# Values of four query tiles in one burst, and the wrapped key tile as two whole-width matmuls

### What does this kernel compute?

```python
content = einsum('bhld,bhmd->bhlm', q, k)
rel_k = einsum('bhld,lmd->bhlm', q, Ek[rel])
rel_q = einsum('bhmd,lmd->bhlm', k, Eq[rel])
logits = (content + rel_k + rel_q + pos_pos) * scale
attn = softmax(logits, axis=-1)
out = einsum('bhlm,bhmd->bhld', attn, v) + einsum('bhlm,lmd->bhld', attn, Ev[rel])
```

### What was edited?

All 40 matmuls of a quad are issued at its fourth step. The wrapped tile becomes two matmuls of full width that accumulate in one region: the second half of each operand tile is a padding of zeros, so each adds only its own 64 rows. kb gets a padding of 64 columns, and GpSimd clears it and the padding of the extra rows once at the start.

```diff
-        kb, qb = sb("kb", [KX, NH0, S], BF16), sb("qb", [KX, NH0, S], BF16)
+        kb, qb = sb("kb", [KX, NH0, S + PAD], BF16), sb("qb", [KX, NH0, S], BF16)
...
+                    ends = (1, kb[:, s0, S - PAD:S + PAD]), (0, ka[:, par, j, 0:2 * PAD])
                     for at in range(first, last_place):
-                        p0, c0 = 0, col + (at - first) * P
-                        for base, key, count in spans(t, key_tile(t, at)):
-                            last = t_.matmul(to[p0:p0 + count, c0:c0 + P], keys[base][:, key:key + count], queries[base], start=True, stop=True)
-                            p0 += count
+                        c0, u = col + (at - first) * P, key_tile(t, at)
+                        tiles = ends if u == WRAP else [(base, keys[base][:, key:key + P]) for base, key, _ in spans(t, u)]
+                        for m, (base, tile) in enumerate(tiles):
+                            last = t_.matmul(to[:, c0:c0 + P], tile, queries[base], start=m == 0, stop=m == len(tiles) - 1)
...
-                over = lambda keys, rows: [(what, c) for what in keys for c in rows]
-                first_rows, last_row, all_rows = range(QD - 1), (QD - 1,), range(QD)
-                quad_parts = (over((0, 1, 2), first_rows), over((3, 4), first_rows) + over((0, 1, 2, 3, 4), last_row),
-                              over((5, 6, 7), all_rows), over(("near", "nearA"), all_rows))
+                quad_parts = (), (), (), (0, 1, 2, 3, 4, 5, 6, 7, "near", "nearA")
...
-                    if at == 0:
+                    if 0 in quad_parts[at]:
                         ge(pe, out_ready, q)
                         if q % 2 == 0:
                             pe.wait_ge(val_in[hd % 2], 16 * (hd // 2 + 1))
-                        pe.wait_ge(tpx_read, QD * (q + 1) - 1)
-                        pe.wait_ge(tpy_read, QD * (q + 1) - 1)
-                    if at == QD - 1:
+                        pe.wait_ge(tpx_read, QD * (q + 1))
+                        pe.wait_ge(tpy_read, QD * (q + 1))
+                    if "near" in quad_parts[at]:
                         pe.wait_ge(near_read, q + 1)
                         pe.wait_ge(nearA_ready, q + 1)
-                    if at == 1:
-                        pe.wait_ge(tpx_read, QD * (q + 1))
-                        pe.wait_ge(tpy_read, QD * (q + 1))
-                    for what, c in quad_parts[at]:
+                    for what, c in [(what, c) for what in quad_parts[at] for c in range(QD)]:
...
+                p.memset(kb[0:KR, :, S:S + PAD], 0.0)
                 p.memset(ka[ONES:KX], 1.0)
+                p.memset(kb[ONES:KX], 1.0)
                 pool.drain()
-                p.memset(kb[ONES:KX], 1.0).then_inc(rows_set, 1)
+                p.memset(kb[ONES:KX, :, S:S + PAD], 0.0)
+                p.memset(ka[ONES:KX, :, :, 0:PAD], 0.0).then_inc(rows_set, 1)
```

More of the change, by code:

```diff
@@ L360, in load_b @@
                     for dst, op in ((qb, OP_Q), (kb, OP_K)):
-                        load_slots(dst[:, hd % NH0], opnd_b, op, hd, b_in[hd % NH0])
+                        load_slots(dst[:, hd % NH0, 0:S], opnd_b, op, hd, b_in[hd % NH0])
                 def load_vals(hd):
@@ L589, in scores @@
                     queries = qa[0:KR, par, j, row], qb[0:KR, s0, row]
-                    keys = ka[0:KR, par, j, PAD:PAD + S], kb[0:KR, s0]
+                    keys = ka[0:KR, par, j, PAD:PAD + S], kb[0:KR, s0, 0:S]
                     if half:
@@ L607, in far @@
                     queries = qa[:, par, j, row], qb[:, s0, row]
-                    keys = ka[:, par, j, PAD:PAD + S], kb[:, s0]
+                    keys = ka[:, par, j, PAD:PAD + S], kb[:, s0, 0:S]
+                    ends = (1, kb[:, s0, S - PAD:S + PAD]), (0, ka[:, par, j, 0:2 * PAD])
                     for at in range(first, last_place):
-                        p0, c0 = 0, col + (at - first) * P
-                        for base, key, count in spans(t, key_tile(t, at)):
-                            last = t_.matmul(to[p0:p0 + count, c0:c0 + P], keys[base][:, key:key + count], queries[base], start=True, stop=True)
-                            p0 += count
+                        c0, u = col + (at - first) * P, key_tile(t, at)
+                        tiles = ends if u == WRAP else [(base, keys[base][:, key:key + P]) for base, key, _ in spans(t, u)]
+                        for m, (base, tile) in enumerate(tiles):
+                            last = t_.matmul(to[:, c0:c0 + P], tile, queries[base], start=m == 0, stop=m == len(tiles) - 1)
                     return last
```

### Where does the old version spend its time?

One profiled execution on the slowest core, in us unless ns is written; L12 is line 12 of the kernel. 1 busy time (PEld: TensorE's weight loads), 2 busy tenths in 40 slices (PEclk: granted clock), 3 DMA queues, 4 the chain that ended last, 5 costly groups with the idle time before them and its releaser, 6 DMA issues.

```text
span 635.6 us, 17055 instructions; the slowest of 8 cores (620.0 to 635.6 us)
## 1 busy us (share of the span) xinstructions
PE 513.7 (81%) x6358; PEld 400.8 (63%) x6358; DVE 373.4 (59%) x1100; ACT 294.8 (46%) x705; POOL 190.5 (30%) x296
## 2 busy tenths in 40 slices
PE   0899463473969999849899999849799999999466
PEld 0576451242658887637688887638688887777344
DVE  4698381962636777735446668526366666667325
ACT  0223310541635556525445556426355566677433
POOL 8111170630403324113033133313131333155311
PEclk9878657556979999879889999869699999999879
DMA  8468886365854245569553445768634423467942
GB/s 234 134 209 258 228 146 192 125 177 184 265 156 138 87 142 164 171 207 302 178 159 111 136 132 146 226 190 259 215 98 138 135 81 116 133 173 122 62 119 76
DMA packets 104408, 103.65 MB, mean 163 GB/s; under 512 B 7948, under 2 KB 87711, under 8 KB 102280
## 3 DMA queue, kind: packets, MB, share of 16 engines
q1 hardware_dynamic: 102792, 99.42, 53.6%
q0 software_dynamic: 1536, 3.15, 4.5%
HBM read 63.56 MB, written 40.03 MB: 163 GB/s over the span
## 4 chain that ended last, share of the span: by engine, by line
PE 46%; DMA 30%; SPq 10%; DVE 7%; issue 3%; ACT 2%; POOL 0%; DVEq 0%; POOLq 0%; ACTq 0%
DMA prow<-prob 12%; PE po L661 11%; PE pk L568 7%; SPq L345 6%; DMA skew<-qlin 6%; PE lg L599 5%; PE tpx L612 4%; PE tpy L628 4%; PE aux L698 3%; PE aux L706 3%; DMA vals_d<-vb 3%; PE tpy L612 2%; PE aux L684 2%; DMA opnd_a<-lo 2%; SPq L445 2%
## 5 line engine op out<-in xcount | busy, mean ns | idle before, releaser
L943 ACT ACTIVATE probT<-tpx 128x512 f32<-128x512 f32 x128 | 77.1, 602 | 143.9 <-PE tpx L612 142.6
L1282 DVE TENSOR_REDUCE least<-lg 128x1 f32<-128x512 f32 x128 | 88.0, 688 | 55.7 <-PE lg L599 55.6
L661 PE MATMUL po<-probT,vals 128*18 128x128 f32 x2048 | 104.5, 289 | 0.0
L1315 DVE TENSOR_REDUCE least<-lg 128x1 f32<-128x256 f32 (+1 forms) x128 | 54.9, 429 | 66.6 <-PE lg L599 65.7
L1024 POOL TENSOR_SCALAR mfull<-nmax 128x4 f32<-128x4 f32 x32 | 7.9, 247 | 265.0 <-DVE nmax L1322 264.9
L955 ACT ACTIVATE prob<-lg,nmax 128x256 f32<-128x256 f32 x128 | 60.4, 472 | 57.4 <-DVE nmax L1322 43.8
L661 PEld LDWEIGHTS po<-probT,vals 128*18 128x18 f32 x2048 | 71.0, 102 | 17.7 <-issue 7.0
L568 PE MATMUL pk<-ka,tabk 99*128 99x32 bf16 x896 | 60.8, 234 | 18.5 <-DVE band L1085 9.6
L599 PE MATMUL lg<-ka,qa 96*128 96x128 bf16 (+5 forms) x288 | 72.3, 278 | 1.0 <-DVE least L1282 0.8
L568 PEld LDWEIGHTS pk<-ka,tabk 99*128 99x128 bf16 x896 | 55.4, 116 | 22.0 <-issue 16.0
L599 PE MATMUL lg<-kb,qb 96*128 96x384 bf16 (+2 forms) x224 | 66.6, 315 | 0.0
(11 more groups left out here) (186 smaller groups left out, 966.5 us busy)
## 6 DMA issues: line engine op xcount, KB each, us to landing
band<-skew SPq DMA_DIRECT2D x16, 1024.0 KB, 7.6
prow<-prob SPq DMA_DIRECT2D x96, 128.0 KB, 2.7
near<-prow SPq DMA_DIRECT2D x64, 128.0 KB, 3.7
wi<-in_wi SPq DMA_DIRECT2D x16, 512.0 KB, 5.6
xn<-in_wo SPq DMA_DIRECT2D x16, 512.0 KB, 5.6
skew<-qlin SPq DMA_DIRECT2D x14, 512.0 KB, 6.8
prow<-prob SPq DMA_DIRECT2D x32, 96.0 KB, 4.5
vals_d<-vb SPq DMA_DIRECT2D x1, 2160.0 KB, 18.0
```

The source lines that it names most:

```text
L661: last = t_.matmul(po[CG * c:CG * c + VW, 0:P], table, probs, start=what == 0, stop=what == "nearA")
L943: a.activation(places(NT // 2, NT), tpx[:], ACT.Exp, scale=-1.0).then_inc(tpx_read, 1)
L1282: v.tensor_reduce(found[:, 0:1], bank(far_bank(n)), AX.X, ALU.min).then_inc(far_least, 1)
L1315: v.tensor_reduce(found[:, 1:2], yb[:, end:], AX.X, ALU.min)
```

### How long did it take before?

| | before |
|---|---|
| median of 3 runs | 635.77 us |
| profiled execution: its time / span of the slowest core | 637.53 / 635.6 us |
| PE busy | 513.7 us (81%), 6358 matmuls |
| DVE busy | 373.4 us (59%) |
| ACT busy | 294.8 us (46%) |
| L661, values from probT | 104.5 us busy, 2048 records |
| granted clock of the slowest core | 0.867 |

### What happened to the run time?

The edit cost 2.3% of the run time.

The changed kernel took 653.92 us (median of 10 runs); the kernel before, run beside it, 640.14 us. The ratio is 1.0233, with a 95% interval of 1.0199 to 1.0266: slower by 2.3%, where 618 us was forecast. Ratios leave out the executions in which four of the eight cores ran longer at a lower clock, so they differ a little from the quotient of the medians. The profiled execution took 656.04 us.

The account below looks back on a forecast made before the run. TensorE, in program order, was taken to hold 46% of the chain, DMA 40%. Values 23 us and wrapped tile 14 us save 37 us of TensorE; 57% gives 21 us, less 3 us: 618 us, range 604 to 632.

Parts of the forecast that it names:

- The fourth strip is free, so a quad costs 2.64 us in place of 3.35: Value matmuls on TensorE: four strips cost as much as three, saving 0.7 us in each of 32 quads, 23 us.
- Five whole-width matmuls take 0.28 us in place of 0.45: Wrapped tile: 0.17 us less in 64 of 128 steps, perhaps 0.1 us in 32 more, 14 us of TensorE.
- 57% of TensorE's saved time reaches the end: Whole kernel: TensorE's 46% of the chain against 81% busy turns 37 us saved into 21 us.
- VectorE setting the pace of the light steps only near the end: Near the end, VectorE limits how far the three steps without values shrink; 3 us taken off the gain.
- The strongest way to the other side: Burst holds back scores, starving VectorE and ScalarE; quads lose 29 us against 14 gained, near 651 us; slower by over 2%: 0.07.

### Why was the prediction wrong?

The main cause: putting all 40 value matmuls of a quad into one step takes them out of the three others, where they had covered the time in which TensorE would have waited for VectorE. With the matmuls and the whole-width tile unchanged, and only dealt over three steps as 12, 12 and 16, the kernel took 629.32 us where the kernel before took 642.1 beside it (ratio 0.9783), against a ratio of 1.0233 in one burst. That difference, 4.5% or 29 us, is what the burst costs; with the burst kept for the first 24 quads alone some 22 us of it remained, with the burst kept for the last 8 alone some 7.

- "The fourth strip is free, so a quad costs 2.64 us in place of 3.35" was right, even cautious: at the full clock the burst took 2.31 us, and the busy time of the probT values on the slowest core fell from 104.5 to 85.8 us although much of it ran at the low clock. The Trainium skill, "TensorEngine Tiling (Array Packing)", section "When to Use Tiling", gives 4x column tiling for a stationary operand of 32 columns. The trace before agrees for the 18 columns here, with 18 records on three strips in 0.77 us and 24 on four in 0.78.
- "Five whole-width matmuls take 0.28 us in place of 0.45" was right to the hundredth. The same page, section "Key Properties", says that a change of tiling mode drains TensorE. The traces fit it, without showing the drain itself: two half-width records with three whole ones took 0.45 us, four whole ones alone 0.23. Only what it is worth at the end was put too high: 57% of 14 us is 8 us, and with the whole-width tile alone the ratio was 0.9924, about 5 us.
- "57% of TensorE's saved time reaches the end" is the step that failed. It turned 37 us of saved TensorE time into a gain of 21, and 18 after 3 us were taken off. It took the share of TensorE in the chain, 46%, as if the work could be moved between steps without changing who waits. Much the same saving (2.56 us a quad in place of 2.31) dealt over three steps gave 14 us, near the 18 that the sum had; in one burst the kernel lost 14.
- The prediction allowed for VectorE setting the pace of the light steps only near the end, and took 3 us off. It happened in the body. On the slowest core, TensorE waited for VectorE's band work in 22 places in place of 3 (16.5 us in place of 9.6), and for the normalised output 30 times, 14.4 us, where the kernel before has no such wait. Most of these gaps lasted 0.4 to 0.7 us. The waits for the band are not what tells the burst from the dealt-out kernel, which has 17.5 us of them in 15 places and is the fastest; the waits for the normalised output are, 0.9 us in one place there.
- The clock was left out of the sum altogether, and it is most of the loss against the kernel before, and a little under half of the 29 us against the dealt-out kernel. It fell from a mean of 0.96 to 0.80 between 165 and 235 us. With matmuls added in the gaps, whose results nobody reads, it rose to 0.98 and 2.0% of the time, 13 us, came back, with the burst still in one piece and the ratio at 1.0029. That rules out that the dense burst lowers the clock. What the filled kernel still lacks against the dealt-out one, 1.0029 against 0.9783, should be the waits that are now filled and not removed, the fill that overshoots them, and the end; these were not measured apart.
- The end was judged too lightly. The last three quads took 26.9 us in place of 22.9, and 20.6 when dealt out. The likely reason, argued and not tested, is that a burst at the fourth step leaves a whole quad to be done after the last probabilities. Besides, in the bursts after 550 us, cores 4 to 7 stalled after some 40 records (9 to 15 us of waits on "issue" on L657 in all, none on cores 0 to 3). What that stall costs at the end is less than it looks: in the changed kernel cores 4 to 7 took 8.8 us longer than cores 0 to 3 in the mean, and 5.3 us longer in the kernel before, run beside the experiments. The parts of the 7 us at the end were not measured apart.
- The strongest way to the other side, with its 651 us, named the right first cause (the scores held back, VectorE starving, the light steps unable to shrink) and came within 3 us of the 653.92 measured. It deserved more than 7%, but its sum came out close by luck: it charged the waits behind VectorE with 29 us and had no term for the clock, which in fact took the 13 us that the added matmuls gave back.

What stays open is how exactly the gaps have to lie for the clock to fall. The amount of idle time alone does not say it: between 165 and 235 us TensorE was busy for 62.2 us of 70 in the changed kernel and 61.4 in the dealt-out one (means of the cores), at clocks of 0.80 and 0.93. The length of the waits does not say it either. In that stretch, the slowest core of the changed kernel (clock 0.76):

```profile
PE pk L568 <- DVE band L1084: 3.3, 5, 0.7
PE tpx L615 <- DVE acc L1273: 2.0, 4, 0.6
```

The slowest core of the kernel dealt out over three steps (clock 0.90):

```profile
PE pk L568 <- DVE band L1084: 8.3, 5, 6.2
```

Core 5 of the same kernel (clock 0.95):

```profile
PE pk L568 <- DVE band L1084: 3.8, 8, 0.7
```

The first has nine short waits, the second one long wait and four short ones, and the third eight waits as short as the first. What core 5 lacks is the waits for the normalised output, which in the changed kernel fall between two waits for the band, 2.0 us after one and 1.6 us before the next. Whether the gaps must follow each other this closely was not tested.

### What carries over to other kernels?

When an engine is nearly full, its filler work is a resource: before gathering it into one burst, look at what each of the other steps will wait for without it. Group matmuls only as far as the strips can be filled side by side (here four), and leave the groups spread over the steps; dealt as 12, 12 and 16 the same saving was worth 2.2%, in one burst it cost 2.3%. After any change that takes work off TensorE, compare the granted clock of one stretch in both profiles, since short new gaps can cost about as much time as the saved work is worth (here 13 us against 14).

### What did the runs show of the hardware?

- Gaps of 0.4 to 0.7 us, three or so between two bursts, went with a fall of the granted clock from 0.96 to 0.80 in a stretch of 70 us; filling them brought it to 0.98. Eight gaps of at most 0.7 us in the same stretch, on a core of the dealt-out kernel, left it at 0.95.
- Two half-width tiles (64 columns of weights) among three whole-width ones cost about 0.17 us more than five whole-width ones (0.45 against 0.28 us; bf16, 128 moving columns).
- In a run of 80 matmul records (and as many weight loads) without a wait, late in the kernel, only the first 40 or so ran at full pace on four of the eight cores; then 1 to 6 came every 0.7 to 0.9 us, and the burst took about 7 us in place of 2.31. It was cores 4 to 7 in the changed kernel and cores 0 to 3 in a kernel with bursts for the last 8 quads alone, on another chip. Earlier in the same kernel the same burst runs through. What holds the matmuls up there was not tested.
